# Cross-attention of four key groups on eight cores: queries projected transposed, values written in place, maxima turned once per chunk, two forms of softmax

## The edit

Units are renumbered by chunk. The query weights are copied into head order, so the projection gives queries transposed, without turning. Constants are built on the chip. Chunks 0 and 1 keep scores with keys in the partitions; chunk 1 adds the logarithm of its sums, taken from a first softmax pass, to its maxima; chunk 0 keeps sums, inverses and division; the last unit (chunk 2) is normalized with queries in the partitions and then turned. Small groups are scored apart. Values of batch 1 have their tokens in another order, so that all values leave PSUM at their partitions. The diff, cut to its core:

```diff
-UNITS = ((0, 1), (0, 0), (1, 1), (1, 0), (2, 0))
+UNITS = ((0, 0), (0, 1), (1, 0), (1, 1), (2, 0))
@@ sync
-                sp.dma_start(wk[g][:, KC * 128:], wk_d[g][:, KC * 128:]).then_inc(w_k[g], 16)
+                sp.dma_start(wk[g][:, KC * 128:KC * 256], wk_d[g][:, KC * 128:KC * 256]).then_inc(w_k[g], 16)
+            for g in range(2):
+                sp.dma_start(wk[g][:, KC * 256:], wk_d[g][:, KC * 256:]).then_inc(w_k_last[g], 16)
...
-            (the DMAs v_all<-v_a, v_all<-v_b and v_pad<-v_small)
@@ tensor
+            def project_queries(k, c):
+                mm = nc.tensor.matmul(turned_at(c), wq[rows, k, c * 128:(c + 1) * 128], xq[k][:, 0:T2], ...)
-            def turn_queries(c): / def turn_groups():
+            def small_scores():
+                for c in range(NC):
+                    for b in range(B):
+                        keys = k_small[:, c * B + b, :, :] if c < 2 else k_small2[:, b, :, :]
+                        mm = nc.tensor.matmul(to, qu[c][:, b, :], keys, start=True, stop=True)
+            def scores(*units):        # 93 of 128 columns; strips of both units in turn
+            def last_scores():         # text and image keys in separate strips
+            def turn_maxima(c):
+                nc.tensor.transpose(maxima_at(c), q_pad[:, c * 128:(c + 1) * 128], ident[:, :])
+            def turn_last():
+                for j in range(2):
+                    for i in range(EB):
+                        mm = nc.tensor.transpose(last_turned[:, j, i * S:(i + 1) * S], p_3[:, j * EB + i, :], ident[:, :])
@@ tensor, the order after the queries (waits mostly left out)
+            text_keys, image_keys of chunks 0, 1
+            scores(0, 1)
+            last_keys()
+            project_queries(1, 2)
+            pe.wait_ge(s_max[0], 1)
+            scores(2, 3)
+            small_part(g, wks, ks_at) x2
+            pe.wait_ge(s_max[1], 1)
+            pe.wait_ge(s_out[0], 1)
+            last_scores()
+            small_keys()
+            values_a((0, 1))
+            pe.wait_ge(k_small_out, 2)
+            pe.wait_ge(qu_set, 3)
+            pe.wait_ge(s_out[1], 1)
+            small_scores()
+            values_a((2, 3))
+            pe.wait_ge(row_small, 1)
+            turn_maxima(0)
+            pe.wait_ge(small_keys_set, 4)
+            values_b((0, 1))
+            pe.wait_ge(sub_small, 1)
+            pe.wait_ge(sub_2, 1)
+            pe.wait_ge(kp_set, 1)
+            turned_scores_of(0)
+            values_b((2, 3))
+            pe.wait_ge(sub_2, 2)
+            small_part(g, wvs, vs_at) x2
+            pe.wait_ge(p_exp[0], 2)
+            sum_groups()
+            pe.wait_ge(z_row, 2)
+            turn_maxima(1)
+            small_sums()
+            turned_scores_of(1)
+            pe.wait_ge(z_inv, 1)
+            pe.wait_ge(vb_out, 2)
+            spread_inverses()
+            pe.wait_ge(norm_2, 5)
+            turn_last()
+            pe.wait_ge(p_exp[1], 2)
+            heads_of(1, b) x2
+            heads_of_last()
+            output(1, n) x3, output_of_last()
+            pe.wait_ge(p_norm, 2)
+            heads_of(0, b) x2
+            output(0, n) x3
@@ scalar, the order
+            query weights k = 2 and part of 1; turned_out(0), (1); kn; turned_out(2)
+            scores_out(2); ks_part; scores_out(3); first_exponentials(3)
+            group_rows(0, 2) <- m_g; first_exponentials(2); Exp of p_small
+            values_out(va_at, 1); Exp of p_2; exponentials(0); exponentials(1)
+            Ln of z_g; vs_part; rz = Exp(-Ln(sums)); values_out x3
+            exponentials(2); exponentials(3); pT[4] <- last_turned; heads_out
@@ vector, the order
+            constants; query weights k = 0 and part of 1; cS; weights_in_heads(g, part) x4
+            keys_out(0), (1)
+            maxima_in_queries(0), (1); maxima_of(3); maxima_of_copy(2)
+            k_small, k_small2; maxima_of(4); small keys to kx
+            small maxima, small differences; last_differences(1)
+            maxima_beside_queries(0); last_differences(0)
+            first_sums(3); first_sums(2); small sums; logs; group_rows(1, ...)
+            sum of p_2 image; maxima_beside_queries(1); sum of p_2 text; inverse; three products into p_3
+            divide(0), divide(1); result x3
@@ gpsimd, the order
+            ident; memsets; ind; spread_1
+            pool.wait_ge(wq_set[1], 2)
+            nc.gpsimd.memset(v_pad[:, :, :].rearrange("p b n -> p (b n)"), 0.0).then_inc(cleared, 1)
+            sum_of; sel_v; c_v (3 copies); weights of chunk 2 x2
+            queries_of_both(0), (1); kp; queries_of_both(2)
+            for n in (3, 2):           # s_1 += negated maxima, by group
+                nc.gpsimd.tensor_tensor(of_group(s_1[:, n - 2, :, :], g), of_group(s_1[:, n - 2, :, :], g),
+                                        over_keys(m_g, n, g), ALU.add)
+            small keys to kp; two products into p_3; xb
```

More of the change, by code:

```diff
@@ L32 @@
 MS = 32
-N_WARM = 38
+N_WARM = 76
+WARM = 64
 ID = 16
@@ L80, in build @@
         wk = [sb(f"wk{g}", [128, KC * C]) for g in range(2)]
-        wkh = [sb(f"wkh{g}", [128, KC, NC * 128]) for g in range(2)]
+        wkh = [sb(f"wkh{g}", [128, KC, C]) for g in range(2)]
         wv = [sb(f"wv{g}", [128, KC, C]) for g in range(2)]
@@ L87, in build @@
         bias = sb("bias", [128, C])
-        const = sb("const", [128, N_CONST])
-        id_block, id_in, sel_k, half, group_of, is_small = (const[:, CONST_AT[n]:CONST_AT[n + 1]] for n in range(6))
+        ones = sb("ones", [128, 128])
         ident = sb("ident", [128, 128])
-        sel_v = sb("sel_v", [128, B * TOK])
+        id_block = sb("id_block", [128, HP])
+        half_of = sb("half_of", [128, 2])
+        group_of = sb("group_of", [128, B, G])
+        sel_k = sb("sel_k", [128, B * N_SML])
@@ L113, in build @@
-        rz = sb("rz", [128, NC, S])
+        wq = sb("wq", [128, 3, NC * 128])
+        q_pad = sb("q_pad", [128, 2 * 128])
+        qs = [sb(f"qs{c}", [128, EB, S]) for c in range(NC)]
+        qt = [sb(f"qt{c}", [128, EB, S]) for c in range(2)]
+        qu = [sb(f"qu{c}", [XC[c], B, S]) for c in range(NC)]
+        kx = sb("kx", [128, 2, 2, B, S])
+        kp = sb("kp", [128, 2, 2, S])
+        kn = sb("kn", [128, B, N_TXT])
+        ks_part = sb("ks_part", [128, C])
+        k_small = sb("k_small", [128, 2 * B, N_SML, HP])
@@ L138, in build @@
[L138 to L143, removed]
@@ new lines, in build @@
+        sum_cleared, spread_set = sem("sum_cleared"), sem("spread_set")
+        rest_set, turned_set, cv_cleared, cv_set, kp_set, small_keys_set = (
+            sem(n) for n in ("rest_set", "turned_set", "cv_cleared", "cv_set", "kp_set", "small_keys_set"))
+        wq_set = [sem(f"wq_set{k}") for k in range(3)]
+        turned = [sem(f"turned{c}") for c in range(NC)]
+        qs_out, ind_set, qu_set = [sem(f"qs_out{c}") for c in range(NC)], sem("ind_set"), sem("qu_set")
+        wk_set = [sem(f"wk_set{c}") for c in range(NC)]
@@ new lines, in build @@
+        k_done, k_out = [sem(f"k_done{c}") for c in range(NC)], [sem(f"k_out{c}") for c in range(NC)]
+        ks_done, ks_out, k_small_done, k_small_out = (
+            sem(n) for n in ("ks_done", "ks_out", "k_small_done", "k_small_out"))
+        s_small, max_small, sub_small, exp_small, sum_small, row_small = (
+            sem(n) for n in ("s_small", "max_small", "sub_small", "exp_small", "sum_small", "row_small"))
+        va_done, va_out, vb_done, vb_out = (sem(n) for n in ("va_done", "va_out", "vb_done", "vb_out"))
@@ new lines, in build @@
+        vs_done, vs_out = (sem(n) for n in ("vs_done", "vs_out"))
+        s_done, s_max = [sem(f"s_done{n}") for n in range(5)], [sem(f"s_max{n}") for n in range(5)]
+        s_out, s_sub, s_exp, s_sum = ([sem(f"{w}{n}") for n in (2, 3)] for w in ("s_out", "s_sub", "s_exp", "s_sum"))
+        z_log, z_step, z_row = (sem(n) for n in ("z_log", "z_step", "z_row"))
+        sub_2, exp_2, sum_2, inv_2, norm_2, turned_2 = (
+            sem(n) for n in ("sub_2", "exp_2", "sum_2", "inv_2", "norm_2", "turned_2"))
@@ new lines, in build @@
+        m_done, m_out = [sem(f"m_done{c}") for c in range(2)], [sem(f"m_out{c}") for c in range(2)]
+        t_done, p_exp = [sem(f"t_done{c}") for c in range(2)], [sem(f"p_exp{c}") for c in range(NC)]
+        z_done, z_ln, z_inv, z_spread, p_norm = (sem(n) for n in ("z_done", "z_ln", "z_inv", "z_spread", "p_norm"))
+        ot_done, ot_out = [sem(f"ot_done{c}") for c in range(NC)], [sem(f"ot_out{c}") for c in range(NC)]
+        out_done, xb_done, res_done, stored = (sem(n) for n in ("out_done", "xb_done", "res_done", "stored"))
@@ new lines, in turned_scores, with maxima_at, spread_at, heads_at @@
+        def turned_scores(n):
+            return pair_of((0, 2, 0, 2)[n])
+        def maxima_at(c):
+            return ps[:, (0, 7)[c], 0:S]
+        def spread_at(n):
+            return pair_of((6, 4)[n])
+        def heads_at(c, b):
+            return ps[:, ((4, 5), (2, 3))[c][b], 0:S]
```

(292 more changed lines are left out.)

621 lines of the change are left out of this document (247 added, 374 removed).

## The computation

```python
B, S, C, CA, HEADS, HD = 16, 128, 320, 512, 20, 16       # keys: 77 text, 4 object, 4 others, 16 image
q = heads(x @ to_q_w)
def sdpa(q, k, v):
    s = einsum('bhqd,bhkd->bhqk', q, k) / sqrt(HD)
    return einsum('bhqk,bhkd->bhqd', softmax(s, -1), v)
out = sum over the groups g of merge(sdpa(q, heads(ctx_g @ to_k_g), heads(ctx_g @ to_v_g)))
return out @ to_out_w + to_out_b + x                      # all in float32
```

## Baseline

| | before |
|---|---|
| time, median of 3 runs | 54.97 us (54.62 to 56.35) |
| the profiled execution: span of the slowest core | 52.4 us (cores 51.1 to 52.4) |
| TensorE matmul busy | 44.5 us, 85% |
| VectorE busy | 26.5 us, 51% |
| ScalarE busy | 15.6 us, 30% |
| GpSimd busy | 9.1 us, 17% |
| mean granted clock of TensorE | 0.992 to 1.000 |

### Profiler output for the unedited kernel

How to read it: one execution, slowest core, us unless ns; L and a number is a source line. 1 busy time by engine, 2 the same in 40 slices (tenths; PEclk the granted TensorE clock), 3 DMA queues, 4 the chain that set the end, 5 groups by cost and what they waited for, 6 DMA issues and landing times.

```text
span 52.3 us, 1424 instructions; the slowest of 8 cores (51.1 to 52.4 us)
## 1 busy us (share of the span) xinstructions
PE 44.5 (85%) x618; PEld 32.6 (62%) x618; DVE 26.5 (51%) x54; ACT 15.6 (30%) x29; POOL 9.1 (17%) x22
## 2 busy tenths in 40 slices
PE   2998999539999999999989879879999869999800
PEld 2997546337999547677845238668878637747300
DVE  2930014808350992349589104824279895890420
ACT  0180004095600008000910424799680020212100
POOL 5900013009680000000000000050508400000000
PEclk9999999999999999999999999999999999999997
DMA  0499999999999999996522003257650000000032
GB/s 0 85 270 171 216 283 322 317 300 345 279 302 353 338 337 317 372 327 194 161 100 64 0 8 25 47 87 241 58 64 0 0 0 13 0 6 0 0 142 109
DMA packets 3322, 8.17 MB, mean 156 GB/s; under 512 B 514, under 2 KB 1445, under 8 KB 3317
## 3 DMA queue, kind: packets, MB, share of 16 engines
q1 hardware_dynamic: 3093, 7.92, 52.6%
q10 hardware_dynamic: 224, 0.18, 1.6%
HBM read 7.52 MB, written 0.33 MB: 150 GB/s over the span
## 4 chain that ended last, share of the span: by engine, by line
PE 57%; DMA 17%; DVE 7%; ACT 5%; issue 4%; SPq 3%
DMA wk<-in_wk 17%; PE ps_t L291 6%; PE ps_t L300 5%; PE ps_p L271 5%; PE ps_p L311 5%; PE ps_o L402 4%; PE ps_p L318 4%; PE ps_t L433 3%; DVE pT L645 2%; DVE q_pad L631 2%; PE ps_p L393 2%; PE ps_t L402 2%; PE ps_s L342 2%; PE ps_s L412 2%; PE ps_s L335 2%
## 5 line engine op out<-in xcount | busy, mean ns | idle before, releaser
L739 POOL COPY v_pad<-v_all 120x128 f32<-120x128 f32 (+1 forms) x6 | 1.4, 274 | 20.7 <-DMA v_all<-v_b 20.7
L291 PE MATMUL ps_t<-cc,wkh 128*128 128x154 f32 x24 | 3.6, 302 | 1.2 <-ACT wkh L556 1.1
L439 PE MATMUL ps_s<-zeros 128*128 128x128 bf16 x38 | 3.6, 283 | 1.0 <-DVE zeros L659 1.0
L291 PEld LDWEIGHTS ps_t<-cc,wkh 128*128 128x128 f32 x24 | 3.2, 190 | 1.6 <-issue 1.3
L251 PE MATMUL ps_o<-xq 128*128 128x320 f32 (+1 forms) x12 | 4.0, 457 | 0.2
L439 PEld LDWEIGHTS ps_s<-zeros 128*128 128x128 bf16 x38 | 3.5, 132 | 1.0 <-DVE zeros L659 1.0
L733 POOL COPY wkh<-wk 128x256 f32<-128x256 f32 x4 | 3.3, 849 | 3.9 <-DMA wk<-in_wk 3.9
L657 DVE COPY wkh<-wk 128x256 f32<-128x256 f32 x4 | 2.3, 622 | 2.5 <-DMA wk<-in_wk 2.5
L631 DVE TENSOR_REDUCE q_pad<-ps_s 128x8 f32<-128x616 f32 (+1 forms) x4 | 2.4, 655 | 2.1 <-PE ps_o L335 1.3
L612 DVE SCALAR_TENSOR_TENSOR kx<-ps_t,half_of,spread_of 128x240 f32<-128x240 f32 x6 | 2.3, 460 | 1.9 <-PE ps_t L300 1.9
L251 PEld LDWEIGHTS ps_o<-xq 128*128 128x128 f32 (+1 forms) x12 | 2.0, 188 | 1.8 <-DMA xq<-in_xq 0.9
(11 more groups left out here) (109 smaller groups left out, 94.9 us busy)
## 6 DMA issues: line engine op xcount, KB each, us to landing
wks<-in_wks SPq DMA_DIRECT2D x2, 640.0 KB, 12.5
wv<-in_wv SPq DMA_DIRECT2D x2, 640.0 KB, 14.5
wvs<-in_wvs SPq DMA_DIRECT2D x2, 640.0 KB, 17.5
wk<-in_wk SPq DMA_DIRECT2D x2, 384.0 KB, 9.6
xq<-in_xq SPq DMA_DIRECT2D x2, 288.0 KB, 5.1
cc<-in_cc SPq DMA_DIRECT2D x1, 512.0 KB, 8.0
wk<-in_wk SPq DMA_DIRECT2D x2, 256.0 KB, 9.0
wo<-in_wo SPq DMA_DIRECT2D x2, 160.0 KB
```

What stands on the lines that cost most here:

```text
L291: nc.tensor.matmul(key_columns(c, 0, N_TXT), k_weights(0, k, c), cT[:, k, 0:B * N_TXT].rearrange("p (b t) -> p b t", b=B), start=(k == 0), ...
L439: nc.tensor.matmul(ps_s[:, 0, 0:128], zeros[:, :], zeros[:, :], start=True, stop=True)
```

## Timing with the edit

New time over old: 0.882, so faster.

| | before | after |
|---|---|---|
| time, median of 6 runs | 54.98 us | 48.47 us (48.41 to 49.24) |
| ratio, 95% interval | | 0.882 (0.878 to 0.886) |
| profiled span of the slowest core | 52.4 us | 46.4 us |
| TensorE / VectorE busy | 44.5 / 26.5 us | 40.2 / 29.2 us |
| ScalarE / GpSimd busy | 15.6 / 9.1 us | 20.5 / 17.8 us |

The kernel became 6.5 us faster, against 4.5 us forecast. Further down, where a die's lower clock disturbed most executions of a kernel, the time of its undisturbed one is given, without interval.

A forecast was written before the change was run, and what follows sets the result against it. The prediction took TensorE to set the order of work once the key weights land, with short hand-offs to VectorE and ScalarE: 54.97 - 6.0 us less TensorE work + 1.5 us new waits = 50.5 us, range 48.0 to 53.0.

The forecast's parts named there:

- 6.0 us less TensorE work: On TensorE after the key weights land: net of work removed and 3.0 us of work added.
- 1.5 us of new waits: On TensorE before the turned scores: 1.5 us of the gain given back as VectorE fills up.
- Sums and spreadings: Two of three group sums (1.01 us each) and two of three spreadings of inverses (1.09 each) go: 4.2 us.
- Five turnings of 0.59 us: Two turnings of queries, three of maxima, four transposes each, give way to two single transposes: about 2.7 us less.
- score passes are fewer and narrower: TensorE's score passes, together with text and image keys of the last chunk side by side: 2.1 us less.
- The additions: New TensorE work: eight weight transposes (1.2), six small-group score products (1.3), a query projection moved (0.5): 3.0 us.
- The wait for the divisions before the last heads: Before the last heads: goes, as chunk 1's heads and outputs cover the last two divisions (1.22 us each); no separate gain given.

The follow-up runs named there:

- both cuts: Kernel before, normalization of chunks 2 and 1 left out and one transpose in place of four for chunk 1's queries and all maxima: 55.14 to 56.01 us, median 55.27.

## Looking back

### Why the prediction was right in its direction and 2 us too high

The forecast was 50.5 us (48.0 to 53.0), from 6.0 us less TensorE work and 1.5 us of new waits; 48.47 us was measured, near the lower end of the range. Two terms missed, in opposite directions: TensorE's work fell by 4.4 us and not 6.0, and its waits fell by 1.7 us where they were to grow by 1.5. That the sum came within 2 us is in part luck, as the two misses partly cancel.

**Main cause.** The kernel is bound by TensorE. From the first key product to the last result TensorE has 4.4 us less work (35.85 to 31.46 us busy on the slowest cores) and 1.7 us fewer gaps (3.29 to 1.63 us), in an order that keeps it full. Making the sums, the spreadings and the turnings of maxima as often again as the old kernel did put 5.4 us of TensorE work back into the new one, and the time went from 48.47 to 53.61 us: 5.1 of the 6.5 us gained. At that rate the 4.4 us are worth some 4.2 us, an estimate; most of what is left are the gaps. The start has little part in it: the first key product starts at 10.45 us before and 10.41 us after on these cores, 0.3 us earlier in the median of all eight.

**Less TensorE work: right kind, oversized.** Forecast 6.0 us, measured 4.4 us. Sums and spreadings, 4.2 us, hold: one of 1.08 us is left where three were, and one spreading of 1.17 us. Five turnings of 0.59 us, 2.7 us forecast, became two single ones of at most 0.33 us each: some 2.4 us. The term that failed is "score passes are fewer and narrower", with the last chunk's keys 2.1 us. They are not fewer: five passes of 32 records before and five after. Narrower did not help: a pass of 93 columns takes 1.10 us and one of 77 and 16 columns 1.07 us, where a pass over all 128 columns took 1.17 us. Only the keys side by side saved: all key products together went from 6.29 to 5.59 us busy, 0.7 us. The additions came to 3.15 us (1.08, 1.44, 0.63), against 3.0 forecast.

**1.5 us given back in new waits: wrong in sign.** The forecast took VectorE to be busy nearly without a gap from 11 to 30 us and GpSimd to subtract beside it, and counted 1.5 us of new waits on TensorE. VectorE was busy for 15.35 of those 19 us, and for 6.38 of 7.0 us from 25 to 32 us. GpSimd subtracted for 3.8 us. TensorE did not wait for either: in the trace the values' products stand between. Leaving out the whole first softmax pass, 8.1 us of work on three engines, moved the time from 48.47 to 47.82 us and left the stretch as long as it was (33.27 against 33.09 us). Waits on TensorE fell by 1.7 us instead. A full engine beside the limiting one is no wait.

**The wait for the divisions before the last heads.** The forecast counted it as going. In the old trace the chain runs through that division, but TensorE was busy with chunk 1's heads and outputs (2.53 of the 2.67 us up to the last heads), so hardly any wait was there to remove. After, the last division ends at 38.4 us and its heads begin at 41.05 us.

**The forecast's silent assumption** was that work taken off TensorE is worth its time wherever it stands. In the old order it was not: with the normalization of three units left out the kernel took 54.73 us, with the turnings cut as well 55.27 us. TensorE then waited 2.1 us for exponentials that the removed products had covered. On a core that kept the full clock, leaving out the normalization alone took 4.1 us or more off TensorE's busy time, yet TensorE was not busy for 5.2 us instead of 2.3 to 3.3 us; on the other cores the granted clock fell to 0.5 as well. With the turnings alone cut, 1.0 us of some 1.3 us did arrive. In the new kernel the values' products, small scores and output products stand where such places would be. These cuts show that the old order cannot use most of the saving; that it is the new order that can, and which of its moves matters most, was not tried.

The Trainium skill, TensorE: Matmul & The Clock Gate, § What's actually happening, says that the throttled state is the default and activity releases it, with 1.2 and 2.4 GHz as the two levels. The trace agrees on the two levels, with 1.86 us and 1.01 us for the same 32 records of heads at granted clocks of 0.5 and 1.0.

### What to carry to other kernels

Before counting removed work as time, ask what its engine would do in its place: if what follows waits for another engine's chain, the removal becomes a wait, and on TensorE the wait can cost the clock too (2.1 us of waiting here, and then 0.5 of the clock on five of eight cores). Remove work and move independent products into the hole in one step. Judge added work on other engines by TensorE's list of waits, not by their busy share, and count small passes by products, not by columns (1.17, 1.10 and 1.07 us here for 128, 93, and 77 or 16 columns). When two traces are compared over a stretch, begin it at the same product in both: the chain of waits need not start there.

### What the runs showed of the hardware

- A wait of 2.1 us, with TensorE busy 0.03 us in it, was followed by a granted clock of 0.5 (1.2 of 2.4 GHz) over some 7 us on the slowest core, though TensorE was working again. With the normalization cut alone five cores of the profiled execution were hit, and three had the same wait and kept 1.000; with both cuts all eight were hit. In the runs beside the one with both cuts, which had no such wait, the clock stayed at 0.985 or above. What decides whether a core is hit is not shown.
- Score products on strips of 32 partitions came at 34 ns a record (32 in 1.10 us) at 93 columns and hardly faster at 77 and 16 (1.07 us). The Trainium skill, TensorEngine Tiling (Array Packing), § Instruction Overhead, says that a product with one column takes as long as one with 60; here the time was nearly flat up to 93 columns of float32 in four strips. No run varied what sets this pace.
- Two of VectorE's weight copies took 1.15 us while GpSimd, and for a part ScalarE, copied beside them, and 0.70 us with both still (kernel before, after). The Trainium skill, GPSIMD Engine Reference, § Specifications, says that GpSimd shares its SBUF interfaces with VectorE and that they contend when a VectorE instruction runs in a 2-port mode or reads two inputs from SBUF. The traces fit that, but no view shows the mode of these copies, and no run varied this alone.

```profile
11.28 1.15 DVE L657 COPY wkh<-wk 128x256 f32<-128x256 f32 x2 [0.70 <-DMA wk<-in_wk]
```

```profile
12.10 0.70 DVE L756 COPY wkh<-wk 128x256 f32<-128x256 f32 x2 [0.60 <-DMA wk<-in_wk]
```
